# The first layer norm of x, from a pass of its own into the loop that sorts the edges

## The diff under test

`norm_pass` is gone. In `order_edges`, SP loads four tiles of x and stores four tiles of h for each group of four edge tiles, in two-deep buffers; DVE works `bn_stats` behind the first tile of a group, `bn_aggr` behind the second, the reciprocal behind the fourth, and the shift at the end; ACT, whose loop now holds two groups, works the square root and the four rectified tiles at the end of a group. The core of the diff:

```diff
-def order_edges(k, ins, starts):
+def order_edges(k, ins, starts, normed):
...
+                def statistics(g, it, half, q):
+                    if q == 0:
+                        dve.wait_ge(x_landed[half], it * 16 + 16)
+                        for n in range(GT):
+                            ins_ = dve.bn_stats(stats[:, half, n, :], xb[:, half, n, :])
+                        ins_.then_inc(stats_ready, 1)
+                    if q == 1:
+                        dve.wait_ge(stats_ready, g + 1)
+                        dve.sem_inc(k.dve_pass, 1)
+                        for n in range(GT):
+                            ins_ = dve.bn_aggr(mv[:, half, n, :], stats[:, half, n, :])
+                        ins_.then_inc(mv_ready, 1)
+                    if q == 3:
+                        dve.wait_ge(x_root_ready, g + 1)
+                        dve.reciprocal(rstd[:, half, :], root[:, half, :]).then_inc(rstd_ready, 1)
+
+                def shifts(g, half):
+                    dve.wait_ge(rstd_ready, g + 1)
+                    dve.scalar_tensor_tensor(shift[:, half, :], mv[:, half, :, 0], -1.0, rstd[:, half, :],
+                                             ALU.mult, ALU.mult).then_inc(shift_ready, 1)
...
                         tile_hot(ahead, b, 1, False)
                         lanes_hot(ahead, b)
+                        statistics(g, it, half, q)
                     c.wait()
...
                     c.mark(dve.scalar_tensor_tensor(place[:, half, :, :], pos_l[:, half, :, :], float(TILES),
                                                     pos_t[:, half, :, :], ALU.mult, ALU.add))
+                    shifts(g, half)
...
+                with act.Fori(0, GROUPS // 2) as it:
+                    for half in range(2):
+                        g = it * 2 + half
+                        for b in range(DEPTH):
+                            weigh(g, b)
+                        act.wait_ge(mv_ready, g + 1)
+                        act.activation(root[:, half, :], mv[:, half, :, 1], ACT.Sqrt, bias=k.eps[:, 0:1]
+                                       ).then_inc(x_root_ready, 1)
+                        act.wait_ge(h_stored[half], it * 16)
+                        act.wait_ge(shift_ready, g + 1)
+                        for n in range(GT):
+                            ins_ = act.activation(hb[:, half, n, :], xb[:, half, n, :], ACT.Relu,
+                                                  bias=shift[:, half, n:n + 1], scale=rstd[:, half, n:n + 1])
+                        ins_.then_inc(h_made, 1)
...
+                nodes(0, 0)
+                nodes(1, 1)
+                attributes(0, 0)
+                with sp.Fori(0, GROUPS // 2 - 1) as it:
+                    attributes(it, 1)
+                    store(it * 2, 0)
+                    nodes(it * 2 + 2, 0)
+                    attributes(it + 1, 0)
+                    store(it * 2 + 1, 1)
+                    nodes(it * 2 + 3, 1)
...
-            lambda: prepare(k, ins),
-            lambda: norm_pass(k, ins["x"], t0),
+            lambda: prepare(k, ins, t0),
```

More of the change, by code:

```diff
@@ L318, in _, with prepare @@
             dve.tensor_tensor(k.w["nj"][:, :], k.w["nj"][:, :], k.wf_diff[:, :], ALU.subtract)
-def prepare(k, ins):
+def prepare(k, ins, normed):
     with ExitStack() as ctx:
@@ L325, in prepare @@
                   for o in ("src", "dst")}
-        order_edges(k, ins, starts)
+        order_edges(k, ins, starts, normed)
         for n, o in enumerate(("dst", "src")):
             plan_steps(k, n, o, starts[o])
-def order_edges(k, ins, starts):
+def order_edges(k, ins, starts, normed):
     nc, s = k.nc, k.s
@@ L369, in order_edges @@
         ea_landed = [sem(f"ea_landed{n}") for n in range(2)]
+        xb, hb = sb("x_first", [P, 2, GT, D]), sb("h_first", [P, 2, GT, D])
+        stats, mv = sb("x_stats", [P, 2, GT, 6]), sb("x_mean_var", [P, 2, GT, 2])
+        root, rstd, shift = (sb(n, [P, 2, GT]) for n in ("x_root", "x_rstd", "x_shift"))
+        x_landed, h_stored = ([sem(f"{name}{n}") for n in range(2)] for name in ("x_landed", "h_stored"))
+        stats_ready, mv_ready, x_root_ready, rstd_ready, shift_ready, h_made = (sem(n) for n in (
+            "x_stats_ready", "x_mv_ready", "x_root_ready", "x_rstd_ready", "x_shift_ready", "h_made"))
         ea_in = ins["edge_attr_70"].rearrange("(p t) c -> p t c", p=P)
@@ L469, in lanes_hot, with group @@
                                       ALU.is_equal).then_inc(lane_ready.sem, 1)
-                def group(g, half, first):
+                def statistics(g, it, half, q):
[17 more added lines that the diff above has]
+                                             ALU.mult, ALU.mult).then_inc(shift_ready, 1)
+                def group(g, it, half, first):
                     c = Chain(k.dve_chain, dve, g, per)
@@ L516, in _ @@
                 for half in range(2):
-                    group(half, half, half == 0)
+                    group(half, 0, half, half == 0)
                 with dve.Fori(1, GROUPS // 2) as it:
                     for half in range(2):
-                        group(it * 2 + half, half, False)
+                        group(it * 2 + half, it, half, False)
                 dve.wait_ge(counted.sem, counted.at(TILES))
@@ L536, in _, with weigh @@
             def _(act):
[L538 to L545, removed]
+                def weigh(g, b):
+                    t = g * DEPTH + b
+                    act.wait_ge(lane_ready.sem, lane_ready.at(t + 1))
+                    for part in range(3):
+                        act.activation(lane_hot[:, b, 1 + part, :], lane_hot[:, b, 0, :], ACT.Copy,
+                                       scale=ew_part[part][:, bass.ds(t, 1)]).then_inc(weighted_ready.sem, 1)
+                with act.Fori(0, GROUPS // 2) as it:
[12 more added lines that the diff above has]
+                        ins_.then_inc(h_made, 1)
                 act.wait_ge(k.dve_chain.sem, k.dve_end)
@@ L583, in _, with attributes, nodes, store @@
             def _(sp):
[L584 to L589, removed]
+                def attributes(it, half):
+                    sp.wait_ge(k.pool_pair[half].sem, k.pool_pair[half].at(it * 128))
+                    sp.sem_inc(k.sp_pass, 1)
+                    sp.dma_start(staged["src"][:, half, :, KEYS:], ea_in[:, bass.ds((it * 2 + half) * GT, GT), :]
+                                 ).then_inc(ea_landed[half], 16)
+                def nodes(g, half):
+                    sp.dma_start(xb[:, half], rows(ins["x"], g * GT, GT)).then_inc(x_landed[half], 16)
+                def store(g, half):
+                    sp.wait_ge(h_made, g + 1)
+                    sp.sem_inc(k.sp_pass, 1)
+                    sp.dma_start(rows(normed, g * GT, GT), hb[:, half]).then_inc(h_stored[half], 16)
+                nodes(0, 0)
[8 more added lines that the diff above has]
+                    nodes(it * 2 + 3, 1)
+                attributes(GROUPS // 2 - 1, 1)
+                for half in range(2):
+                    store(GROUPS - 2 + half, half)
                 for half in range(2):
                     sp.wait_ge(ea_landed[half], 16 * (GROUPS // 2))
+                    sp.wait_ge(x_landed[half], 16 * (GROUPS // 2))
+                    sp.wait_ge(h_stored[half], 16 * (GROUPS // 2))
             @block.gpsimd
@@ L1833, in bank @@
     return k.ps[:, n, :].rearrange("p (t d) -> p t d", t=GT)
[L1836 to L1857, removed]
 def sage_pass(k, h, w_self, w_neigh, bias, out, x=None, x_out=None):
```

## What the kernel has to compute

```python
def _layernorm(x, axis=-1, eps=1e-05):
    m = jnp.mean(x, axis=axis, keepdims=True)
    v = jnp.var(x, axis=axis, keepdims=True)
    return (x - m) / jnp.sqrt(v + eps)
...
edge_index = jnp.stack([src, dst])
h = jnp.maximum(_layernorm(x, axis=-1), 0.0)
x = x + _L0_gnn_ref(h, src, dst, ...)      # sums h[src] over the edges of each dst, twice
h = jnp.maximum(_layernorm(x, axis=-1), 0.0)
x = x + _L1_gnn_ref(h, edge_index, edge_attr_70, ...)
...
```

## Where the time went without the edit

| what | us |
|---|---|
| time, median of 3 runs | 7960.28 (7957.03 to 7961.65) |
| span of the profiled execution | 9826.6 |
| PE busy in the span | 5302.4 (54%) |
| DVE busy | 4795.0 (49%) |
| POOL busy | 4792.3 (49%) |
| ACT busy | 3534.9 (36%) |

### One profiled run, no edit

One profiled execution on the slowest core, in us unless ns is written; L12 is line 12 of the kernel. 1 busy time (PEld: TensorE's weight loads), 2 busy tenths in 40 slices (PEclk: granted clock), 3 DMA queues, 4 the chain that ended last, 5 costly groups with the idle time before them and its releaser, 6 DMA issues. The chain is left out here.

```text
span 9826.6 us, 161870 instructions
## 1 busy us (share of the span) xinstructions
PE 5302.4 (54%) x26904; PEld 4018.3 (41%) x26905; DVE 4795.0 (49%) x16746; ACT 3534.9 (36%) x9747; POOL 4792.3 (49%) x5341
## 2 busy tenths in 40 slices
PE   4555551254765567345555566745574445445455
PEld 2222220154764456233333355645413335444444
DVE  6555556555545568222222235943488834334344
ACT  2333333400440038211111145732357744444323
POOL 2555551455235532544444311256448866666565
PEclk8777775556885679677777799976785566666667
DMA  0000005543754369222222246944465534344455
GB/s 22 21 21 21 22 21 155 168 115 106 219 172 113 108 212 336 81 55 56 57 57 57 62 136 205 317 143 125 137 232 171 171 108 129 118 120 128 131 169 171
DMA packets 905188, 1220.99 MB, mean 124 GB/s; under 512 B 201617, under 2 KB 518612, under 8 KB 905062
## 3 DMA queue, kind: packets, MB, share of 16 engines
q1 hardware_dynamic: 583430, 674.26, 22.2%
q0 software_dynamic: 204128, 479.18, 16.1%
q10 hardware_dynamic: 117504, 66.35, 2.3%
HBM read 715.24 MB, written 504.56 MB: 124 GB/s over the span
## 5 line engine op out<-in xcount | busy, mean ns | idle before, releaser
L1271 POOL DMA_INDIRECT ring<-table,staged x1568 | 1570.7, 1002 | 862.4 <-issue 430.1
L1347 PE MATMUL ps<-ring,hot 128*128 x6272 | 1295.3, 380 | 1220.9 <-DVE hot L1310 552.0
L1347 PEld LDWEIGHTS ps<-ring,hot 128*128 128x128 f32 x6272 | 1159.8, 280 | 1356.8 <-issue 1354.7
L1106 PE MATMUL ps<-ring,hot 128*128 x3136 | 740.4, 409 | 909.0 <-issue 315.5
L1047 POOL DMA_INDIRECT ring<-table,staged x784 | 749.4, 956 | 624.9 <-PE ps L1106 394.9
L1106 PEld LDWEIGHTS ps<-ring,hot 128*128 128x128 f32 x3136 | 637.2, 296 | 1012.6 <-issue 1007.6
L1310 DVE TENSOR_TENSOR hot<-iota,rel_dst 128x512 f32<-128x512 f32 x588 | 407.7, 693 | 1077.1 <-ACT ps L1364 419.9
L1087 DVE SCALAR_TENSOR_TENSOR acc<-acc,keep_now,ps 128x128 f32<-128x128 f32 x1568 | 537.3, 343 | 447.4 <-remote 186.6
L482 DVE CUSTOM_DVE_ANT_0 products<-onehot_tile,ps 128x392 bf16<-128x392 bf16 x784 | 419.9, 559 | 631.6 <-remote 452.1
L603 POOL DMA_INDIRECT rec_src<-staged_src,place x392 | 376.8, 961 | 587.4 <-DVE place L504 443.7
L544 ACT ACTIVATE lane_hot<-lane_hot,ew_part 128x128 bf16<-128x128 bf16 x1176 | 385.5, 391 | 748.5 <-DVE lane_hot L468 529.2
(11 more groups left out here) (404 smaller groups left out, 12916.0 us busy)
## 6 DMA issues: line engine op xcount, KB each, us to landing
seed<-table SPq DMA_DIRECT2D x392, 256.0 KB
h<-table SPq DMA_DIRECT2D x294, 256.0 KB
table<-out POOLq DMA_DIRECT2D x294, 256.0 KB
x<-x SPq DMA_DIRECT2D x196, 256.0 KB
agg<-acc SPq DMA_DIRECT2D x784, 64.0 KB
agg<-acc ACTq DMA_DIRECT2D x784, 64.0 KB
agg<-agg SPq DMA_DIRECT2D x196, 256.0 KB
residual<-y POOLq DMA_DIRECT2D x196, 256.0 KB
```

The lines of the kernel that those rows point to most:

```text
L1106: pe.matmul(k.ps[:, q, 0:cols], hot[:, q, :], ring[:, bass.ds(places[q], cols)], start=True, stop=True).then_inc(s.step_done.sem, 1)
L1271: pool.indirect_dma_start(ring[:, q * D:(q + 1) * D], None, table, bass.IndirectOffsetOnAxis(ap=staged[:, b, q:q + 1], axis=0)).then_inc(k ...
L1347: pe.matmul(flat[:, bass.ds(banks[q], D)], hot[:, region * REGION + q, :], ring[:, bass.ds(slots[q], D)], start=False, stop=True, skip_gro ...
```

## Forecast, written ahead of the run

The prediction took PE and DVE taking turns to pace the sorting loop, with POOL not bounding it alone. It summed 7960 - 184 (pass removed) + 100 (added work showing) to about 7880 us, range 7790 to 7975.

## Timing with the edit

Change in run time: -2.2%.

The kernel takes 7786.12 us (median of 4 runs, 7778.99 to 7789.53) against 7960.13 us before: ratio 0.9777, 95% interval 0.9765 to 0.9789, 174 us less. The profiled execution of after spans 7783.6 us and took 7785.19 us by its own time, so this profile shows the pace of the timed runs. The profile before did not, with 9826.6 us of span against 7960; the first experiment replaces it.

A forecast was written before the change was run, and what follows sets the result against it.

The forecast's parts named there:

- the pass is bound by ACT: Norm pass: ACT is busy throughout its middle, 1.72 us a group of five instructions, about 169 us for 98 groups.
- its removal gives 184 us: Norm pass: taking it out saves about 169 us of groups plus 15 us at its ends, together about 184 us.
- its first load, last store, entry and exit: Ends of the norm pass: first load, last store and one block entry and exit, estimated at 15 us together.
- half of the 201 us of added DVE work shows in the loop: Sorting loop: of 201 us of new DVE work in 98 groups, half lengthens the loop, about 100 us.
- the pace of the loop: Sorting loop: a group takes 14.0 us; POOL waits 151.4 us for DVE's places, so POOL alone does not bound it.
- the price of the work: Sorting loop: four statistics, four aggregates and two short operations cost DVE 2.05 us a group, 201 us for 98 groups.
- The argument that DVE and PE take turns: Sorting loop: PE and DVE alternate, and new work delays the next reading; PE waits 112.3 of 600 us for readings.
- the reserve that part of DVE's idle time could be filled: Sorting loop: part of DVE's idle 6.4 us a group is waiting for PE or scatters, which new work can fill.
- The slower outcome that the prediction named: Sorting loop: all 201 us shows and degree matmuls come 0.3 us a group later, about 8005 us; slower had chance 0.13.

The follow-up runs named there:

- the first experiment: The kernel before, unchanged, profiled a second time: it took 7973.62 us, with a span of 7972.0 us.

## Looking back

### Why the prediction was wrong

The main cause of the measured outcome, 174 us less: the norm pass went, and the same work costs almost nothing in the sorting loop, because POOL paces that loop and not DVE, which got the work. Between the loop's last scatter and the first gather of the sums lay 331.2 us before and 141.7 us after, 189.5 us less; the loop itself took 1010.5 us before and 1024.0 us after, 13.5 us more. POOL issues eight scatters a group at 1.26 us each (0.96 us and a gap of 0.30), 10.1 us of the 10.3 us that a group took, while in 600 us DVE was busy for 438 us, ACT for 303 us and the DMA engines at a share of 0.14. A kernel with the norm left out altogether was no faster than the change (ratios to before 0.9767 and 0.9777, with overlapping intervals), and the norm in the loop with the pass kept as well cost 14 us (ratio 1.0017). A ninth scatter a group in the kernel before made the loop 109.9 us longer, of the 123 us that 98 scatters of 1.26 us hold.

- Right: that the pass is bound by ACT, at 1.72 us a group of five instructions, and that its removal gives 184 us, 15 us of them an estimate for its first load, last store, entry and exit. The traces give 189.5 us, so that estimate was about 5 us short.
- Wrong, and the step that failed: the sentence that half of the 201 us of added DVE work shows in the loop, about 100 us. 13.5 us showed, and these 86.5 us are nearly all of the 94 us between the 7880 us forecast and the 7786.12 us measured; that "half" was a guess with no row behind it. Two things were mis-read. The first is the pace of the loop. The prediction took 14.0 us a group, POOL waiting 151.4 us in 600 for DVE's places, and concluded that POOL does not bound the loop. That came from a profiled execution whose span of 9826.6 us was 1,866 us longer than the timed runs. A second profile of the same kernel, with a span of 7972.0 us, has 10.32 us a group and 0.6 us of such waits in 600. POOL's own sum was there in the first profile too: eight scatters of 0.96 us and eight gaps of 0.30 us make 10.1 us a group. No pace of the loop can be under that, and a profile 1,866 us longer than the timed runs gave no reason to take 14.0 us for the timed pace.
- The second is the price of the work. The prediction multiplied 281 and 158 ns, the means of one statistic and one aggregate, by four each, and with two short operations came to 2.05 us of DVE a group. The instructions overlap: the busy column of the same rows has 85.3 us for 392 statistics and 37.3 us for 392 aggregates, 0.22 and 0.10 us each, so the sum is 0.87 + 0.38 + 0.3 = 1.55 us. DVE's whole busy time rose by less still, from 438.07 us for 58.1 groups to 499.15 us for 57.4 groups, 7.54 to 8.70 us a group.
- The argument that DVE and PE take turns was right as a description, and so was the reserve that part of DVE's idle time could be filled; its size was not. DVE waited for PE 35.0 us in 600 before and 0.7 us after, and for scatters to land 120.1 us before and 95.1 us after: 2.67 us a group before, 1.67 us after. The wait for PE stood between DVE's own readings and went from 0.60 to 0.01 us a group. That fits what the traces have for a whole DVE group, from its first reading of ranks to its places: the median of 96 groups rose only from 8.15 to 8.55 us, while DVE's busy time rose by 1.16 us a group.
- The slower outcome that the prediction named, all of DVE's idle time being fixed delay at the turn of PE's and DVE's loops, did not come: of the 156.8 us that DVE idled before its readings in 600 us, 120.1 ended with the landing of scatters and 35.0 with PE, and the new work took part of both.

What is left of the cost, 13.5 us, is a round trip and not DVE's load. A group's half of the buffers is filled by DVE, scattered by POOL, and free for DVE again when the scatter has landed. After the change one such trip in the timeline of all engines runs from 606.05 us, where POOL starts a group's scatters, to 626.69 us, where it starts the next in the same half:

```profile
606.05 0.96 POOL L670 DMA_INDIRECT rec_src<-staged_src,place  x1 [0.67 <-issue]
...
614.88 0.99 POOL L670 DMA_INDIRECT rec_dst<-staged_dst,place  x1 [0.30 <-issue]
...
617.19 0.56 DVE L509 CUSTOM_DVE_ANT_0 products<-onehot_tile,ps 128x392 bf16<-128x392 bf16 x1 [1.70 <-DMA rec_dst<-staged_dst,place]
...
625.74 0.13 DVE L532 SCALAR_TENSOR_TENSOR place<-pos_l,pos_t 128x8 int32<-128x8 int32 x1
...
626.69 0.96 POOL L670 DMA_INDIRECT rec_src<-staged_src,place  x1 [0.66 <-issue]
```

9.82 us of scatters, 1.32 us until DVE may start, 8.55 us of DVE up to the places, 0.95 us until POOL starts: 20.64 us for two groups, against 16 times 1.26 = 20.2 us of POOL. The label "issue" on the 0.66 us hides that this was a wait for DVE: POOL usually starts 0.30 us behind its last scatter and here started 0.36 us later than that, and it started 0.95 us behind the start of the instruction that makes the places, as it does where the profile names that wait (0.96 us in the kernel with eight more statistics a group). Between the first and last scatter, gaps of 0.45 to 1.2 us before a scatter number 49 after and 11 before. What all gaps hold beyond 0.30 us each adds up to 32.5 us after and 15.6 before, and the scatters themselves took 3.5 us less: that is the 13.5 us. The loads of x and the stores of h did not add to it by a later landing: DVE starts 1.30 us behind the record of the last scatter before the change and 1.31 us after it (medians of 96 groups).

With the 8.15 us of a DVE group before the change, the same trip comes to 9.82 + 1.30 + 8.15 + 0.96 = 20.2 us, POOL's own time. So the trip had no slack before the change either, and further DVE work shows: four and eight statistics a group added to the change lengthened its loop by 29.5 and 65.9 us, about half of what they added to DVE's group (0.62 and 1.43 us in 98 groups). That the trip counts each DVE group for two groups, and so halves the price, is worked out from these timelines; no run with three halves was made to prove it.

The 1.32 us behind the last scatter's record is where reading POOL's rows as transfers would go wrong. The Trainium skill, page "Perfetto Trace Analysis", section "DMA Instruction — SWDGE (GPSIMD)", says that the profiler ends such an instruction when the last core of GpSimd has made its descriptors, and not when the data has moved. This trace agrees: the scatter's record ends at 615.87 us, and the DVE instruction that needs it landed starts at 617.19 us.

### What to carry to other kernels

Before a stage's rows are used, set the profile's span beside the timed runs: where they differ by a quarter, waits and rates of a loop in it are not those of the timed kernel, while the sum of an engine's own instructions and fixed gaps still is a floor that can be trusted. Find the engine whose instructions and gaps add up to the whole stretch; work for another engine is then nearly free where it fills that engine's waits, and shows where it lengthens the round trip through the buffers beyond the pacing engine's time, whatever the other's own busy share. Price added work by the busy column divided by the count, since the mean of one instruction counts overlap twice.

### What the runs showed of the hardware

- The first profile of the kernel before, span 9826.6 us, was not evenly stretched. The norm pass ran at the same pace as in the second (349 ACT instructions in 120 us there, 234 in 80 us here), while a group of the sorting loop took 14.0 us against 10.32 us, at a granted TensorE clock of 0.73 to 0.76 there and 0.83 here. Its loop has idle stretches of 4 to 6 us labelled "issue" on PE and "remote" on DVE. What held the engines in them was not found out.
- With more DVE work the mean granted TensorE clock in the loop was higher: 0.83 before and 0.84 after the change, 0.92 with four and 0.93 with eight more statistics a group (400 to 1000 us), while PE's busy time fell from 430.18 to 399.30 and 396.07 us in the same 600 us. A longer group with the same matmuls would by itself lower PE's share; here the time of one matmul of the degrees fell too, from 387 to 358 ns. The cause was not looked for.
- POOL's scatters of 128 records take 0.96 to 0.97 us and the gap between two 0.30 us in every kernel here, whether the record is 16 bytes (rec_dst) or 292 bytes (rec_src): 962 and 964 ns after the change.
- In four traces of the loop (before, after, with four and with eight more statistics) POOL stands still six times for about 2.2 us (once 1.7 us before the change), always 14 groups apart, 145 to 156 us, with nothing named as the cause. With a ninth scatter a group in the kernel before there is no such pause.
